# A Mamba and attention kernel whose dense Mamba layers are cut into single pieces between the maxima and attention weights, and whose weave is re-weighted

## The chip, the cores and the metric

The kernel runs on one core of a Trainium2 chip. The metric is the device time of one launch in microseconds (us), the median of several launches. The engines are TensorE (PE, matrix products), VectorE (DVE), ScalarE (ACT), GpSimd (POOL) and SyncE (SP, which only issues DMAs here). They run in parallel, each through its own list of instructions, and wait for one another on semaphores.

## What is computed

The batch has 16 elements. Each is a sequence of T = 1152 tokens of width 128: 1024 embedded image tokens and 128 text tokens. An element goes through two Mamba layers and then three attentions with a small network. Cut to what matters:

```python
h = concat(x @ W_tok + pe, txt)
u = layernorm(h)
for l in range(2):                                   # Mamba
    xin, z = split(u @ Wi)                           # 256 channels each
    xs = silu(conv4(xin) + conv_b)                   # depthwise, 4 taps
    dt, Bc, Cc = split(xs @ Wx)                      # 8, 16, 16 columns
    delta = softplus(dt @ Wdt + bdt)
    for t in tokens:                                 # 16 states per channel
        s = exp(delta * A) * s + (delta * xs) * Bc
        y = (s * Cc).sum(states)
    u = layernorm(((y + xs * D) * silu(z)) @ Wo + u)
h = h + u
# h -> layernorm, router (two experts chosen), then
# TEMPORAL attention (causal), SPATIAL attention, CROSS attention, 8 heads of 16,
# softmax(q k^T / 4) v each, then layernorm and a GELU network
```

softplus is computed as relu(v) + log(1 + e) with e = exp(-|v|), and for e below 2**-10 with e * (1 - e/2) in place of the logarithm.

## The kernel before

Everything is written as two lists of named steps, `M_ORDER` (Mamba of one element) and `A_ORDER` (attention of one element). A step has its instructions on each engine that has a part in it; every engine goes through the same merged list, so the position of a step in the list is its position on all engines. The loop body `BODY`, run 14 times, holds the attention of element b (steps marked "A"), the rest of the Mamba of element b+1 ("R") and the head of the Mamba of element b+2 ("H", up to the step `SPLIT`). Ahead of the loop stand the whole Mamba of element 0 and the head of element 1; behind it `LAST_BODY` (no head) and `EPILOGUE` (attention alone).

`beside` builds the body from nine parts of the attention. `woven(first, second)` merges two lists so that their sums of `weight(step)` grow in proportion. The parts are: *first* (layer norms, router, projections), *t_tops* (the maxima of the scores of the TEMPORAL attention), *t_exps* (its softmax weights and products with v), *s_tops* and *s_exps* (the same for SPATIAL), *turn* (projections for CROSS), *c_tops*, *c_exps*, and *end* (the network). In a tops part PE makes two heads' scores in one of two pairs of PSUM banks (step `max`, L754) and DVE reduces them (step `top`, L1187): 36 such pairs for a half of TEMPORAL, 54 for a half of the others, two halves for each attention. PE may be at most two of them ahead of DVE, since there are two bank pairs. In an exps part PE makes scores (L780), ACT takes their exponential (L966), PE multiplies with v (L798).

Mamba's steps in a layer, in order: `conv` for two halves u of the channels (24 PE instructions, in the first 3 PSUM banks, the "slot"), `silu_x` (ACT), `dbc` (PE), `dt_rows`, `bc_rest`, `bc_mid`, `bc_parts`, `dt` (PE) and `abs` (ACT: Abs, Relu, Exp) for both u, `log` (ACT), then for each u `small` (DVE), `z` (PE), `delta` (DVE), `silu_z` (ACT); then `first`, and 48 times `drive` (DVE, L1098) and `scan` (DVE, L1109; ACT, L859; POOL, L1255; PE, L597 and L673). A layer ends with `sums`, `gate` and a layer norm (`cen`, `cen_copy`, `var`, `dev`, `rstd`, `spread`, `norm`). All products of dense steps (PE) go through the one function

```python
def dense(pairs, rows=P):
    for c in range(CH):
        for i, (lhsT, rhs) in enumerate(pairs):
            x = mm(PS[0:rows, c, 0:C3], lhsT, rhs[:, c * C3:(c + 1) * C3], start=(i == 0), stop=(i == len(pairs) - 1))
    return x
```

so that a dense step is one block of 6 to 24 PE instructions (an fp32 product of 384 columns is recorded as two). The input of the next element is loaded by the step `load` into `xs`, which holds the previous element's data until its last `cen`.

## Time and profile before

| what | value |
|---|---|
| median of 3 runs | 16826.47 us (16818.27 to 16828.23) |
| the profiled execution | 16810.22 us, its span 16808.4 us |
| mean granted PE clock | 0.891 of full speed |
| busy share | PE 77%, DVE 64%, ACT 42%, POOL 18% |

The span is from the first to the last instruction. Busy time of an engine is the time in which at least one of its instructions runs. The granted clock is the share of full speed that the chip gave to PE: it is 1.0 or 0.5 (2.4 or 1.2 GHz) at any time. The 14 passes of the loop run from 800.7 to 15174.7 us, 1026.7 us each; stretches of the trace below are those of the pass of element 7, which begins at 8007 us.

### The profile page before, as it was taken

To read this page: it belongs to the slowest core of one execution; us is meant where nothing else is said; L and a number is where in the kernel's file an instruction comes from. 1 tells how busy PE (TensorE), PEld (TensorE's weight loads), DVE (VectorE), ACT (ScalarE), POOL (GpSimd) and SP (SyncE) were. 2 spreads that over 40 slices of the span, in tenths; PEclk is the share of its full clock that TensorE was granted. 3 is DMA by queue.
4 is the path that set the end of the run, shared out by engine and by line. 5 is a ranking of instruction groups with operands and counts; after the bars stand their busy time and mean duration, and the time that the engine had idled before them with its cause. 6 is when DMAs were issued, how large, how long until landed. Compare 5 with 4: busy or idle time off the path is not lost. (4 is left out here: it accounts for less than half of the span.)

```text
span 16808.4 us, 198320 instructions
## 1 busy us (share of the span) xinstructions
PE 12885.5 (77%) x62344; PEld 5574.0 (33%) x62344; DVE 10709.9 (64%) x12274; ACT 7110.8 (42%) x10099; POOL 3090.7 (18%) x2596
## 2 busy tenths in 40 slices
PE   5577777777778777787777877777777777877777
PEld 2233333333333333333333333333333333333232
DVE  6766575665756667666675656657666575666743
ACT  2234444344444434454345443444434444443434
POOL 2312221111211112111122211222111121111200
PEclk7788988989889898898889989899898888988989
DMA  1111211112111121111212111121111211112110
GB/s 39 48 39 39 58 36 39 39 34 56 39 47 33 31 54 39 47 38 30 49 39 56 39 35 40 39 58 36 41 39 32 55 39 47 34 33 51 38 39 16
DMA packets 378568, 690.30 MB, mean 41 GB/s; under 512 B 51888, under 2 KB 250544, under 8 KB 373760
## 3 DMA queue, kind: packets, MB, share of 16 engines
q1 hardware_dynamic: 377440, 676.42, 16.8%
q8 instruction: 566, 9.27, 0.2%
q14 instruction: 562, 4.60, 0.1%
HBM read 567.09 MB, written 106.46 MB: 40 GB/s over the span
## 5 line engine op out<-in xcount | busy, mean ns | idle before, releaser
L1187 DVE TENSOR_REDUCE max<-PS 128x2 f32<-128x768 f32 (+2 forms) x4608 | 3984.3, 919 | 1903.8 <-PE PS L754 1578.4
L754 PE MATMUL PS<-k_stack,big 128*128 128x512 bf16 x9216 | 3121.0, 439 | 1856.4 <-DVE max L1187 1491.6
L966 ACT ACTIVATE big<-PS 128x768 f32<-128x768 f32 (+2 forms) x4608 | 3396.9, 784 | 1522.9 <-PE PS L780 1174.1
L1255 POOL TENSOR_TENSOR ring<-ring 128x768 f32<-128x768 f32 x1536 | 2801.4, 1824 | 3240.3 <-DVE ring L1109 3076.9
L597 PE MATMUL PS<-ring,W 128*128 128x384 f32 x6144 | 2509.2, 532 | 53.3 <-POOL ring L1255 35.5
L1109 DVE TENSOR_TENSOR_SCAN ring<-ring,last 128x384 f32<-128x384 f32 x2048 | 2302.2, 1164 | 307.4 <-ACT ring L859 179.1
L780 PE MATMUL PS<-big,k_stack 128*128 128x384 bf16 (+2 forms) x9216 | 2139.4, 329 | 222.8 <-ACT big L966 108.5
L859 ACT ACTIVATE ring<-delta,a_neg 128x384 f32<-128x384 f32 x3072 | 1713.0, 608 | 1342.4 <-DVE ring L1109 1068.4
L1098 DVE TENSOR_TENSOR ring<-dx,PS 128x768 f32<-128x768 f32 x1536 | 1438.4, 936 | 1122.6 <-PE PS L673 1122.3
L754 PEld LDWEIGHTS PS<-k_stack,big 128*128 128x128 bf16 x9216 | 670.6, 102 | 4177.0 <-DVE max L1187 3427.2
L798 PE MATMUL PS<-big,v_aug 128*32 128x384 f32 (+2 forms) x18432 | 1931.4, 493 | 17.7 <-ACT big L966 17.7
L1250 POOL COPY last<-ring 128x2 f32<-128x2 f32 x1024 | 206.0, 201 | 8984.3 <-DVE ring L1109 8984.3
L597 PEld LDWEIGHTS PS<-ring,W 128*128 128x128 f32 x6144 | 1236.0, 208 | 630.0 <-issue 126.1
L780 PEld LDWEIGHTS PS<-big,k_stack 128*128 128x128 bf16 x9216 | 659.6, 98 | 2225.9 <-ACT big L966 1401.7
L673 PE MATMUL PS<-bc_parts,CB 96*128 96x384 bf16 x1504 | 529.1, 352 | 973.5 <-DVE ring L1098 915.5
L1109 DVE TENSOR_TENSOR_SCAN ring<-ring 128x384 f32<-128x384 f32 x1024 | 1136.9, 1151 | 188.4 <-ACT ring L859 161.7
L956 ACT ACTIVATE a_t<-PS 12x1024 bf16<-12x1024 f32 x192 | 121.7, 634 | 1815.8 <-PE PS L766 1815.3
L798 PEld LDWEIGHTS PS<-big,v_aug 128*32 128x32 f32 x18432 | 371.8, 109 | 786.0 <-issue 634.2
L1213 DVE TENSOR_TENSOR heads_o<-heads_o,PS 128x1024 f32<-128x1024 f32 x192 | 143.4, 748 | 738.0 <-PE PS L815 737.9
L673 PEld LDWEIGHTS PS<-bc_parts,CB 96*128 96x128 bf16 x1504 | 154.1, 102 | 1352.0 <-DVE ring L1098 1220.4
L579 PE MATMUL PS<-h_pad,conv_wi 128*128 128x384 f32 x1536 | 522.5, 497 | 9.8 <-ACT xs L882 3.9
L869 ACT ACTIVATE ring<-PS 128x1152 f32<-128x1152 f32 x48 | 54.2, 1130 | 1122.2 <-PE PS L579 1122.2
(174 smaller groups left out, 10353.5 us busy)
## 6 DMA issues: line engine op xcount, KB each, us to landing
ring<-c_dram SPq DMA_DIRECT2D x1536, 192.0 KB, 3.0
parts_dram<-parts SPq DMA_DIRECT2D x288, 288.0 KB, 2.8
k_stack<-parts_dram SPq DMA_DIRECT2D x576, 144.0 KB, 5.1
big<-parts_dram SPq DMA_DIRECT2D x576, 144.0 KB
big<-params SPq DMA_DIRECT2D x16, 3084.0 KB, 11.0
h_dram<-ring SPq DMA_DIRECT2D x16, 576.0 KB, 2.8
hA<-h_dram SPq DMA_DIRECT2D x16, 576.0 KB, 3.8
big<-zero_dram SPq DMA_DIRECT2D x32, 288.0 KB
```

The costliest lines, as they stand in the source:

```text
L579: x = mm(PS[0:rows, c, 0:C3], lhsT, rhs[:, c * C3:(c + 1) * C3], start=(i == 0), stop=(i == len(pairs) - 1))
L597: x = mm(PS[:, u, 0:C3], identf, state[:, r % RING, u, :], start=(n == 0), stop=(n == NS - 1))
L673: mm(PS[:, 2, 0:C3], pick[:, n, :], bc_parts[0:96, k * C3:(k + 1) * C3], start=True, stop=True).then_inc(S["b_bcast"], 1)
L754: x = mm(dst, q_stack[:, r, 2 * p + j, qb * P:(qb + 1) * P], k_stack[:, r, 2 * p + j, k0:k0 + WIDE], start=True, stop=not diag)
L780: x = mm(PS[:, base + j, s:C3], k_stack[:, r, h, kb * P:(kb + 1) * P], q_stack[:, r, h, qc * C3 + s:(qc + 1) * C3], start=True, stop=not diag)
L798: x = mm(PS[32 * h:32 * h + 32, VALUE, s:C3], v_aug[:, kb, 4 * (q % 2) + h, :], wts[:, (n + h // 2) % 4, h % 2, s:C3], start=(kb == 0), st ...
L859: x = A(decay[:, r % 2, u, :], delta[:, u, k * C3:(k + 1) * C3], ACT.Exp, scale=a_neg[:, col:col + 1])
L966: A(wts[:, n % 4, :, s:C3], PS[:, bank(step):bank(step) + 2, s:C3], ACT.Exp, scale=HD ** -0.5).then_inc(S[READ[step]], 1)
L1098: tt(state[:, r % RING, :, :], dx[:, :, k * C3:(k + 1) * C3], PS[:, 2, 0:C3].unsqueeze(1).broadcast_to([P, U, C3]), ALU.mult).then_inc(S[" ...
L1109: x = nc.vector.tensor_tensor_scan(state[:, r % RING, u, :], decay[:, r % 2, u, :], state[:, r % RING, u, :], 0.0 if k == 0 else last[:, u ...
L1187: reduce(max3[:, qb, 2 * p:2 * p + 2, c], PS[:, b0:b0 + 2, off:off + cols], AX.X, ALU.max).then_inc(S[READ[("max", q, i)]], 1)
L1255: add(state[:, r % RING, :, :], state[:, r % RING, :, :], c, ALU.mult).then_inc(S["out_ready"], 1)
```

## The change

It touches six things:

- **Pieces.** `conv`, `cen`, `z`, `dbc` and `dt` become several steps each: one bank of 384 columns for a piece, and half a bank (2 of the 4 taps) for `conv`. The new table `PIECES` says how many, and `dense` computes one piece.
- **Weights.** The new table `SPACE` gives each Mamba step a weight of its own, where it was 1.9 for all that are no scan or drive.
- **Where the parts stand.** The head of the Mamba is cut at other places. Behind *first* stand 5 scans alone, the last 4 of layer 1 stand alone ahead of *c_tops*. `sums`, `gate` and the norm of layer 0 move from *s_tops* to *t_exps*. Of layer 0 of the next element, everything from `dt` on moves from *c_tops* to *c_exps*; *c_exps* then holds 6 scans in place of 14, *end* 12 in place of 10. `SPLIT` is at scan 18 instead of 24.
- **Load.** The next element's tokens go to the scratch tiles `m_t1` and `bc_rest` at the begin of *c_tops*, in place of `xs` at the end of its Mamba part.
- **small.** Of its five DVE instructions one (the comparison) stays. The two that compute 1 - e/2 and (e + 1) - 1 become three on ACT (the second needs two there), the other two go to POOL.
- **delta.** DVE waits for POOL's part first.

```diff
+PIECES = dict(cen=CH, conv=2 * CH, z=CH, dbc=CH, dt=CH)
+SPACE = dict(cen=2.0, conv=1.3, z=0.65, dbc=1.3, dt=0.65, cen_copy=2.4, dev=0.6, silu_x=1.4, silu_z=1.4, dt_rows=2.5, bc_mid=1.4,
+             abs=3.5, log=2.5, affine=1.4, var=1.2, spread=1.2, emb=2.0, first=0.5, emb_add=0.6, rstd=0.8, norm=0.6,
+             bc_rest=0.6, bc_parts=0.6, small=1.0, delta=0.6, gate=0.6)
...
-    return order + [("affine", L), ("sum",)]
+    steps = []
+    for s in order + [("affine", L), ("sum",)]:
+        steps += [("chunk", s, c) for c in range(PIECES.get(s[0], 0))] or [s]
+    return steps
...
-ENTRY = place("scan", 0, 0)
-SPLIT = place("scan", 0, 24)
+HALF = place("chunk", ("dt", 0, 0), 0)
+SPLIT = place("scan", 0, 18)
...
-    order = woven(first, rest[SPLIT:place("scan", 0, 40)]) + t_tops
-    order += woven(t_exps, rest[place("scan", 0, 40):place("sums", 0)])
-    order += woven(s_tops, rest[place("sums", 0):second])
+    order = woven(first, rest[SPLIT:place("scan", 0, 34)]) + rest[place("scan", 0, 34):place("scan", 0, 39)] + t_tops
+    order += woven(t_exps, rest[place("scan", 0, 39):norm_done])
+    order += woven(s_tops, rest[norm_done:second])
     order += woven(s_exps, rest[second:place("scan", 1, 27)])
-    order += woven(turn, rest[place("scan", 1, 27):place("sums", 1)])
-    order += woven(c_tops, rest[place("sums", 1):] + head[:ENTRY])
+    order += woven(turn, rest[place("scan", 1, 27):place("scan", 1, 44)]) + rest[place("scan", 1, 44):tail - 1]
+    order += woven(c_tops, rest[tail - 1:tail] + head[:1] + rest[tail:] + head[1:HALF])
     if not next_too:
         return order + c_exps + end
-    order += woven(c_exps, head[ENTRY:place("scan", 0, 14)])
-    return order + woven(end, head[place("scan", 0, 14):SPLIT])
+    order += woven(c_exps, head[HALF:place("scan", 0, 6)])
+    return order + woven(end, head[place("scan", 0, 6):SPLIT])
...
+        tokens, texts, pe_cols = m_t1[0:FEAT, 0:IMG], m_t1[:, IMG:T], bc_rest[:, 0:IMG]
...
-                        sp.wait_ge(S["m_full"], at(em, "m_full", SLOT[("cen", L)] + 1 - PER["m_full"]))
+                        sp.wait_ge(S["y_sum"], at(em, "y_sum", 0))
...
+                        taps = range(c % 2 * TAPS // 2, (c % 2 + 1) * TAPS // 2)
...
+                    elif what == "small":
...
+                        A(m_t1, dx[:, u, :], ACT.Identity, scale=-0.5, bias=1.0)
+                        A(m_t2, dx[:, u, :], ACT.Identity, bias=1.0).then_inc(S["one_plus"], 1)
+                        act.wait_ge(S["one_plus"], at(em, "one_plus", 2 * l + u + 1))
+                        A(m_t2, m_t2, ACT.Identity, bias=w("minus")).then_inc(S["small_in"], 1)
...
-                        ts(e_small, e, SMALL_E, None, ALU.is_lt)
-                        ts(m_t1, e, -0.5, 1.0, ALU.mult, ALU.add)
-                        m_step(ts(m_t2, e, 1.0, 1.0, ALU.add, ALU.subtract))
-                        tt(m_t1, m_t1, e, ALU.mult)
-                        m_step(tt(m_t2, m_t2, e, ALU.subtract))
+                        m_step(ts(e_small, dx[:, u, :], SMALL_E, None, ALU.is_lt))
                     elif what == "delta":
...
+                        dve.wait_ge(S["small_ready"], at(em, "small_ready", 2 * l + u + 1))
...
+                    elif what == "small":
+                        l, u = step[1:]
+                        pool.wait_ge(S["small_in"], at(em, "small_in", 2 * l + u + 1))
+                        add(m_t1, m_t1, dx[:, u, :], ALU.mult)
+                        add(m_t2, m_t2, dx[:, u, :], ALU.subtract).then_inc(S["small_ready"], 1)
```

The first place is PE's list in the loop body, in *c_tops*, where the convolution of the next element begins (L579 and L592 are the dense products, L754 and L786 the score products of one `max`, REGISTER_ALU the computation of a semaphore's target). Before:

```order
L754 MATMUL PS<-k_stack,big 128x512 x2
L639 REGISTER_ALU
L579 MATMUL PS<-h_pad,conv_wi 128x384 x12
L746 REGISTER_ALU
L754 MATMUL PS<-k_stack,big 128x512 x2
```

And of the changed kernel:

```order
L786 MATMUL PS<-k_stack,big 128x512 x2
L659 REGISTER_ALU
L592 MATMUL PS<-h_pad,conv_wi 128x384 x2
L778 REGISTER_ALU
L786 MATMUL PS<-k_stack,big 128x512 x2
L778 REGISTER_ALU
L786 MATMUL PS<-k_stack,big 128x512 x2
L592 MATMUL PS<-h_pad,conv_wi 128x384 x2
```

Where all twelve products of one `conv` stood between two maxima, two stand there now, and two to four maxima follow before the next two.

The second place is ACT's list in *c_exps* (L966 and L1010 are the exponentials of the attention, L859 the decays of a scan, L944, L945 and L947 ACT's part of `small`, L1000 a copy of the turned maxima). Before:

```order
L966 ACTIVATE big<-PS 128x768
L918 REGISTER_ALU
L859 ACTIVATE ring<-delta,a_neg 128x384 x2
L963 REGISTER_ALU
L965 REGISTER_ALU
L966 ACTIVATE big<-PS 128x768
```

And of the changed kernel:

```order
L1010 ACTIVATE big<-PS 128x768
L939 REGISTER_ALU
L943 REGISTER_ALU
L944 ACTIVATE ring<-dx 128x1152
L945 ACTIVATE ring<-dx 128x1152
L947 ACTIVATE ring<-ring,W 128x1152
```

Between two exponentials stood nothing but the two decays of a scan; now `abs`, `log`, `small` and `silu_z` with their full rows of 1152 columns stand there too, with seven ACT_TABLE_LOAD in this part of ACT's list where there was none.

The third place is DVE's list at the end of *first* (L1178 and L1216 write v, L1098 and L1136 are the drive of a scan, L1109 and L1147 the scan, L1187 the first maximum, L1156 a gate). Before:

```order
L1178 TENSOR_TENSOR v_aug<-PS,chosen 128x8x16
L1095 REGISTER_ALU
L1098 TENSOR_TENSOR ring<-dx,PS 128x768
L1185 REGISTER_ALU
L1187 TENSOR_REDUCE max3<-PS 128x2
```

And of the changed kernel:

```order
L1216 TENSOR_TENSOR v_aug<-PS,chosen 128x8x16
L1156 TENSOR_TENSOR xs<-PS,zs 128x2x384
L1145 REGISTER_ALU
L1147 SCALAR_TENSOR_TENSOR ring<-ring,last 128x384 x2
L1133 REGISTER_ALU
L1136 TENSOR_TENSOR ring<-dx,PS 128x768
L1145 REGISTER_ALU
L1147 SCALAR_TENSOR_TENSOR ring<-ring,last 128x384 x2
```

Behind the last write of v one drive stood before the first maximum; now a gate and five pairs of scan and drive stand there.

## Rows read from the trace of the kernel before

**Rows 1.** The page: busy time of each engine and its share of the span.

```profile
PE 12885.5 (77%) x62344; PEld 5574.0 (33%) x62344; DVE 10709.9 (64%) x12274; ACT 7110.8 (42%) x10099; POOL 3090.7 (18%) x2596
```

**Rows 2.** Windows of element 7's pass: *t_exps*, *s_tops*, *c_tops*, *c_exps*.

```profile
core 0: us, PE busy (x) PEld busy (x) DVE busy (x) ACT busy (x) POOL busy (x), PEclk, DMA share, GB/s
8175.00:8258.00 83.00, 75.66 (x592) 32.49 (x591) 29.69 (x32) 61.24 (x98) 14.51 (x8) 0.98 0.26 56
8258.00:8432.00 174.00, 128.72 (x449) 50.65 (x447) 129.65 (x155) 34.98 (x35) 0.00 (x0) 0.88 0.09 15
...
8652.00:8841.00 189.00, 130.32 (x420) 50.92 (x418) 127.25 (x155) 35.30 (x35) 4.41 (x2) 0.82 0.04 12
8841.00:8962.00 121.00, 113.19 (x757) 38.33 (x757) 43.48 (x48) 97.64 (x143) 28.06 (x28) 0.99 0.08 23
```

**Rows 3.** Windows without a head: *c_tops*, *c_exps* of LAST_BODY, *s_tops* of EPILOGUE.

```profile
15823.00:15937.00 114.00, 80.72 (x291) 22.54 (x290) 99.51 (x126) 9.13 (x11) 4.41 (x2) 0.97 0.02 6
15937.00:16037.00 100.00, 94.00 (x687) 26.26 (x687) 2.06 (x4) 83.52 (x116) 0.00 (x0) 0.98 0.01 2
...
16305.00:16418.00 113.00, 79.51 (x302) 22.90 (x300) 101.58 (x127) 4.52 (x7) 0.00 (x0) 0.97 0.11 15
```

**Rows 4.** Timeline of DVE in *c_tops*: start, duration, instruction, idle time before it.

```profile
8669.59 5.28 DVE L1187 TENSOR_REDUCE max<-PS 128x2 f32<-128x768 f32 x6 [5.21 <-PE PS L754]
...
8708.45 0.96 DVE L1187 TENSOR_REDUCE max<-PS 128x2 f32<-128x768 f32 x1 [12.60 <-PE PS L754]
...
8723.84 1.82 DVE L1187 TENSOR_REDUCE max<-PS 128x2 f32<-128x768 f32 x2 [1.33 <-PE PS L754]
...
8757.77 5.28 DVE L1187 TENSOR_REDUCE max<-PS 128x2 f32<-128x768 f32 x6 [7.15 <-PE PS L754]
```

**Rows 5.** Groups of PE's instructions in *c_tops*.

```profile
L579 PE MATMUL PS<-h_pad,conv_wi 128*128 128x384 f32 x48 | 15.8, 485 | 0.0
...
L626 PE MATMUL PS<-W,ring 128*128 128x1 f32 x36 | 4.1, 245 | 0.0
...
L611 PE MATMUL PS<-xs,W 29*128 29x384 f32 (+1 forms) x6 | 3.8, 797 | 8.9 <-DMA xs<-params 8.9
```

**Rows 6.** Groups of the whole span, each shape apart: DVE's parts of `small` and `delta`.

```profile
L1085 DVE COPY_PREDICATED ring<-ring 128x1152 f32<-128x1152 uint8 x64 | 92.0, 1438 | 10.0 <-DVE ring L1083 9.9
...
L1078 DVE TENSOR_TENSOR ring<-ring,dx 128x1152 f32<-128x1152 f32 x64 | 86.9, 1358 | 2.2
...
L1076 DVE TENSOR_SCALAR ring<-dx 128x1152 f32<-128x1152 f32 x64 | 48.2, 752 | 0.0
```

**Rows 7.** Timeline of ACT in *c_tops*: `abs`, `log`, `silu_z`.

```profile
8788.48 1.22 ACT L900 ACTIVATE ring<-PS,W 128x1152 f32<-128x1152 f32 x1 [2.90 <-PE PS L579]
...
8791.88 1.28 ACT L908 ACT_TABLE_LOAD   x1
8793.18 2.22 ACT L908 ACTIVATE ring<-dx 128x1152 f32<-128x1152 f32 x2
...
8807.89 1.13 ACT L886 ACTIVATE zs<-PS 128x1152 f32<-128x1152 f32 x1
```

**Rows 8.** Timelines: scans alone (DVE), first maximum of *t_tops* (DVE, PE), scores in *c_tops* (PE).

```profile
413.61 0.92 DVE L1098 TENSOR_TENSOR ring<-dx,PS 128x768 f32<-128x768 f32 x1
...
417.58 0.92 DVE L1098 TENSOR_TENSOR ring<-dx,PS 128x768 f32<-128x768 f32 x1
...
8109.29 0.42 DVE L1187 TENSOR_REDUCE max<-PS 128x2 f32<-128x256 f32 x1 [14.47 <-PE PS L757]
...
8108.00 0.61 PE L754 MATMUL PS<-k_stack,big 128*128 128x512 bf16 x1 [15.95 <-DMA big<-parts_dram]
...
8757.14 1.03 PE L754 MATMUL PS<-k_stack,big 128*128 128x512 bf16 x4
```

**Rows 9.** Timeline of POOL in *c_tops*: its sum of two tiles.

```profile
8691.26 2.61 POOL L1258 TENSOR_TENSOR ring<-h,h_pad 128x1152 f32<-128x1152 f32 x1 [35.93 <-ACT h_pad L878]
```

More of the change, by code:

```diff
@@ L575, in program, with dense @@
             def program(order, elements):
-                def dense(pairs, rows=P):
-                    for c in range(CH):
-                        for i, (lhsT, rhs) in enumerate(pairs):
-                            x = mm(PS[0:rows, c, 0:C3], lhsT, rhs[:, c * C3:(c + 1) * C3], start=(i == 0), stop=(i == len(pairs) - 1))
+                def dense(pairs, c, rows=P, steps=None):
+                    for i, (lhsT, rhs) in enumerate(pairs):
+                        if steps is not None and i not in steps:
+                            continue
+                        x = mm(PS[0:rows, c, 0:C3], lhsT, rhs[:, c * C3:(c + 1) * C3], start=(i == 0), stop=(i == len(pairs) - 1))
                     return x
@@ L1339, in pack @@
     parts["masks"] = masks
+    parts["minus"] = np.full((P, 1), -1.0, np.float32)
     parts["eps"] = np.full((P, 1), EPS, np.float32)
```

80 lines of the change are left out of this document (52 added, 28 removed).

## The prediction, written before the changed kernel was run

> **What bounds the kernel now.** I read the page first: no engine is near 100% of the span (PE 77%, DVE 64%) [rows 1]. So the bound changes inside a pass, and I cut one pass into the stretches of its nine parts by the ends of the maxima and the reads, and asked for the windows [rows 2]. The reader is to see two kinds of stretch. In *t_exps* and *c_exps* PE is busy 75.66 of 83 us and 113.19 of 121 us: PE is the bound. In *s_tops* (174 us) and *c_tops* (189 us) PE is busy 128.72 and 130.32 us, DVE 129.65 and 127.25 us: neither is the bound, each waits some 45 to 60 us for the other. These two are 35% of the pass. The same parts without dense Mamba work take 113 us (*s_tops*) and, with the end of layer 1 only, 114 us (*c_tops*), with DVE busy 101.58 and 99.51 us [rows 3].
>
> Where the waits come from is in DVE's timeline [rows 4]. A `conv` is 24 instructions, by the group 15.8 us for 48 [rows 5], so 7.9 us at full clock or 0.33 us each. The maximum behind it waited 7.15 us. The `cen` ahead (18 instructions, 5.9 us) cost 5.21 us, a `var` (half of 4.1 us, 2.06 us) 1.33 us. In all three the wait is the block's PE time less 0.75 us, what DVE has in hand. The largest, 12.60 us, is the load: PE stood 8.9 us until the tokens had landed in `xs` [rows 4, 5].
>
> **The change, term by term, for one pass.** "Stall" is DVE's wait in a tops part.
>
> *Pieces.* A piece of `conv` or `dbc` is 4 instructions, 1.32 us, its stall 1.32 - 0.75 = 0.57 us, provided that PE is two maxima ahead again when it comes. Two maxima stand between most pieces at the least. PE makes two in 1.03 us (at 8757.14 [rows 8]), with a piece 2.35 us; DVE takes 0.87 us for one (5.28 us for 6 [rows 4]), with the stall 1.74 + 0.57 = 2.31 us, so PE is just back in time. So a `conv` costs 3.4 us where it cost 7.15, `dbc` (12 instructions, 4 us) 1.7 us where 3.25 stood; pieces of `dt`, `z` and the first `cen` (0.66 us) are under 0.75 us and cost nothing: the maxima hide them, and without those they cost their 0.66 us.
>
> *c_tops.* DVE loses `small` and `delta` of layer 0. For one u that is 3 x 0.75 + 2 x 1.36 for `small` and 1.44 + 3 x 1.36 for `delta` (the four plain products of two tiles are alike) [rows 6], 10.5 us, so 21 us for both: DVE's work is 127.25 - 21 = 106.3 us. Its waits: 14.5 us in the part with the end of layer 1 only (114 - 99.51 [rows 3]), less 1.5 us for `cen` in three pieces; then of the head `emb` 1.2 us (3.8 us were at half clock, no wait for the load any more), `var` and `spread` 2.8 us, `conv` 6.8 us, `dbc` 1.7 us. That is 25.5 us. For the pieces of `conv` that stand together around a `turn`, and for stretches at half clock, where a piece takes twice its time, I add 4 us. Sum 136 us, against 189: **-53 us**.
>
> *s_tops.* DVE loses 2 x (2 x 0.75 + 2 x 1.36) = 8.4 us of `small` and some 3 us of the moved gate and norm: 129.65 - 11.4 = 118.3 us. Its waits: those of the attention alone, 113 - 101.58 = 11.4 us [rows 3], the pieces of `conv` and `dbc` 8.5 us, and 2 us for the waits behind `silu_x`. Sum 140 us, against 174: **-34 us**.
>
> *t_exps.* PE is the bound, and gets one scan more and `sums`, `cen`, `var`, `spread`: 1.6 + 2.6 + 5.9 + 2.1 + 2.2 = 14.4 us (0.33 us an instruction [rows 5]; a scan has four and one of half the size, `sums` eight). ACT gets two more table loads. **+16 us**; between 13 (some fits into the 7 us in which PE idles) and 20.
>
> *c_exps.* Eight scans leave. Fourteen had made it 121 instead of 100 us, so they are worth 12 us. `dt` and `z` come, 24 instructions, 7.9 us of PE. ACT gets bursts: twice `abs` (2 x 1.22 + 1.15), `log` (1.28 + 2.22 + 1.28 for the way back), twice `small` (3 x 1.15; the logarithms show 1.1 to 1.15 us for a full row), twice `silu_z` (1.13 between two loads of 1.28) [rows 7], one load at the start: 28 us in eight bursts. The eight scans take 9 us of decays along, so ACT rises from 97.64 to about 116 us; PE falls to 107 (eight scans of 1.6 us less, 7.9 more). Exponentials and products go hand in hand, so PE stands when a burst outlasts what it has in hand, which is two scores ahead and two products, some 2 us. That leaves about 13 us. Bounds: all bursts covered, -4 us; none covered, +24 us. I take **+9 us**.
>
> Table loads are where a rule speaks against the change. In the trace a load of 1.28 us at 8791.88 is followed by the logarithm at 8793.18 [rows 7], so a switch costs 1.30 us. The Trainium skill (ScalarE: Activation LUTs, What ACT_TABLE_LOAD costs) adds a drain of about 1.38 us to each switch. By the rule the seven loads would cost *c_exps* some 10 us more; the trace shows no such drain, and I leave it out.
>
> *first.* Five more pairs of scan and drive. Alone one takes 3.97 us (417.58 - 413.61 [rows 8]), all 20 us. They stand where DVE waited 14.47 us, since PE waited 15.95 us for the DMAs of the stacks [rows 8]. **+5.5 us**. The cover is that wait: without it they would cost 20. What they make late is only the first maximum; the DMAs are issued ahead of them.
>
> *end.* Two more scans. At the 21 us for 14 of *c_exps* that is **+3 us**. *s_exps* and *turn* hold the same scans; **0**.
>
> *POOL and the chain of `small`.* POOL's add of two tiles takes 2.61 us [rows 9], two of them 5.2 us, where DVE took 2.7. From `small` on ACT to the end of `delta` it is 3.5 + 5.2 + 5.5 + waits, 14.5 us. In *c_exps* twelve exponentials and a `silu_z` stand between ACT's two `small`, 12 us and more, which with `small` itself (3.5 us) covers it by a microsecond. In the tops DVE stands at `delta` if POOL is late; there too the distance (12 us from `log`) is about the need. Counted at nothing, at most 5 us a pass.
>
> **Sum.** -53 - 34 + 16 + 9 + 5.5 + 3 = -53.5 us a pass, 14 passes: -749 us. LAST_BODY: 5.5 + 16 - 34 - 1.5 = -14 us. Prologue: `SPLIT` is six scans earlier, -24 us; in its three layer heads nothing covers `small`: the first one (3.5 + 5.2 us) now stands behind `log`, the second is 4 us longer, 13 us a head, +39 us. EPILOGUE unchanged. Together -748 us from the profiled execution's own 16810 us: 16062. The median of the runs shown is 16 us above it; I predict **16075 us**, -4.5%.
>
> **Rivals.**
>
> *A: pieces still cost their whole time* (the distance between them is too short, or the clock is low where they stand). For: 0.57 us rests on PE being two maxima ahead each time, and 36% of *c_tops* ran at half clock (0.82 [rows 2]). Against: PE needs less than DVE for two maxima. Price: 48 pieces in both parts at 0.7 us, 34 us a pass: -20 us instead of -54, total about 16550 us.
>
> *B: c_exps pays for all of ACT's bursts and for the chain.* For: ACT at 116 us is then above PE, with both over 85% busy; the distance of 12 exponentials is close to the need. Against: bursts are spread out. Price: +24 and 5 us instead of +9, so -34 us a pass: 16360 us.
>
> *C, the other side: PE runs the tops parts at 1.2 GHz.* The clock stood at 0.88 and 0.82 there [rows 2], and it was low for single stretches behind idle times of PE. Smaller pieces mean more short idle times in place of few long ones. Taking PE's busy time times the clock, it has 128.72 x 0.88 - 13 = 100 and 130.32 x 0.82 - 8 = 99 us of work at full clock. All at half clock, 200 and 198 us, more than now: +35 us in place of -87, the pass +68 us, total about 17780 us. It decides when the two parts together save less than the other terms' 33 us, at a low clock in 66% of their time (199 x 1.66 = 330 us against 363 now less 33); now it is 24% and 36%. Against: DVE's long blocks without maxima, behind which PE idled, leave *c_tops*, and PE's share of busy time in *c_tops* rises from 0.69 to about 0.79. The Trainium skill (TensorE: Matmul & The Clock Gate, A second HAM failure mode: psum-queue depth-cycling) tells of frequent micro-idles that make the clock swing; the profile of before has such swings, but behind waits of several microseconds.
>
> *D: no change*, since what the tops save is paid back in *t_exps*, *c_exps* and *first*: their cost would have to be 87 us instead of 33. Nothing in the rows gives that.
>
> **How the numbers follow.** My forecast 0.62 (15900 to 16250: tops 6 us either way each, *c_exps* -4 to +18, *t_exps* 13 to 20); B 0.13; A 0.14; C 0.04; D 0.02; more than forecast, under 15900, 0.05. The range reaches from the forecast's low end to between B and A: 15880 to 16440. A measurement of this kernel tells 0.2% (34 us) from no change: faster 0.94, same 0.02, slower 0.04.
>
> **What the profile after would show.** *c_tops* near 136 and *s_tops* near 140 us with no wait of 7 or 12 us in DVE's timeline, but many of 0.4 to 0.8; *t_exps* near 99, *c_exps* near 130 with ACT busier than PE; no 15 us wait for the stacks at the first maximum. Wrong would make me: waits of over 1.3 us behind each piece (A), ACT idle at `small` or PE idle over 25 us in *c_exps* (B), a clock under 0.7 in the tops (C), or DVE standing at `delta` for POOL.

## The result, and the profile after

The changed kernel takes 16524.07 us (median of 3 runs, 16507.94 to 16550.82) against 16826.47: a ratio of 0.9829, 95% interval 0.9816 to 0.9842. It is faster, by 1.7% where 4.5% were forecast, and lies outside the range. The profiled execution has a span of 16549.0 us; it is the slowest of the three, while that of before lies 16 us below its median, so the two profiles lie 259 us apart where the medians lie 302. The page of after, which answers to [rows 1]:

```profile
PE 12888.9 (78%) x62344; PEld 5670.4 (34%) x62344; DVE 10516.2 (64%) x12018; ACT 7449.8 (45%) x10376; POOL 3484.6 (21%) x2724
```

The shares hardly differ; the answer is in the parts again. The windows of element 7's pass are now, in this order, *first*, *t_exps*, *s_tops*, *c_tops*, *c_exps* (columns as in [rows 2]):

```profile
7865.00:7982.00 117.00, 71.35 (x237) 45.01 (x238) 87.44 (x103) 42.65 (x65) 43.47 (x35) 0.76 0.49 119
8047.00:8153.00 106.00, 94.31 (x660) 46.37 (x658) 35.48 (x41) 67.84 (x105) 16.36 (x9) 0.94 0.20 46
8153.00:8299.00 146.00, 109.62 (x385) 42.32 (x383) 119.48 (x142) 37.36 (x36) 10.88 (x4) 0.88 0.10 18
8521.00:8654.00 133.00, 105.80 (x394) 43.04 (x393) 105.88 (x136) 15.89 (x16) 4.41 (x2) 0.93 0.03 11
8654.00:8806.00 152.00, 126.71 (x745) 38.34 (x743) 34.95 (x36) 120.04 (x155) 22.48 (x16) 0.86 0.04 13
```

The same parts as means over the 14 passes, cut at the same marks (ends of maxima and of reads) in both traces, against the terms of the sum:

| part | before | after | change | forecast |
|---|---|---|---|---|
| *first* | 102.6 | 116.5 | +13.9 | +5.5 |
| *t_tops* | 65.8 | 65.1 | -0.7 | 0 |
| *t_exps* | 83.9 | 105.8 | +21.9 | +16 |
| *s_tops* | 175.1 | 144.4 | -30.7 | -34 |
| *s_exps*, *turn* | 220.5 | 222.7 | +2.2 | 0 |
| *c_tops* | 190.8 | 132.5 | -58.3 | -53 |
| *c_exps* | 121.8 | 152.4 | **+30.6** | **+9** |
| *end* | 62.0 | 63.5 | +1.5 | +3 |
| pass | 1026.7 | 1007.3 | -19.4 | -53.5 |

Some 4 us a pass, between the end of *end* and the mark at which *first* is counted from, stand in no part.

The prologue is 15.3 us longer (forecast 39 - 24 = 15) and LAST_BODY 4.1 us shorter (forecast 14). The tops parts did what was forecast; the loop gained 19.4 us a pass instead of 53.5, and 21.6 of the missing 34 us are in *c_exps*.

**The tops parts.** DVE's timeline in *c_tops*, which answers to [rows 4]; 1.34 us is the wait behind a piece of `cen` (six products), 0.69 us that behind a piece of `conv` (four, 0.57 in the forecast):

```profile
8536.54 3.55 DVE L1225 TENSOR_REDUCE max<-PS 128x2 f32<-128x768 f32 x4 [1.34 <-PE PS L786]
8541.43 7.01 DVE L1225 TENSOR_REDUCE max<-PS 128x2 f32<-128x768 f32 x8 [1.34 <-PE PS L786]
...
8619.47 1.82 DVE L1225 TENSOR_REDUCE max<-PS 128x2 f32<-128x768 f32 x2 [0.69 <-PE PS L786]
```

The group of the maxima in *c_tops*, of before and then of after, has the sum of its waits as the first number behind the bar:

```profile
L1187 DVE TENSOR_REDUCE max<-PS 128x2 f32<-128x768 f32 x108 | 96.8, 951 | 61.5 <-PE PS L754 61.3
```

```profile
L1225 DVE TENSOR_REDUCE max<-PS 128x2 f32<-128x768 f32 x108 | 96.5, 950 | 26.4 <-PE PS L786 26.3
```

No wait of 7 or 12 us is left (the largest are 3.43 and 4.01 us, where pieces stand together around a `turn`, as forecast), DVE's work is 105.88 us (forecast 106.3) and its waits 26.4 us (25.5, and 4 kept in reserve).

**Where c_exps went.** Of the 152 us PE is busy 126.71 at a clock of 0.86, which is 109.0 us of work at full clock (forecast 107), and idle 25.3 (forecast 21 to 23: 8 before and 13 to 15 of bursts). What the sum lacks is 126.7 - 109.0 = 17.7 us: PE ran slower. Before, the clock was 0.99 there [rows 2]. It fell at two kinds of place. First the start: two windows of 17 us each, from the end of *c_tops* on, and then the same start before the change:

```profile
8651.80:8668.90 17.10, 14.91 (x46) 3.48 (x46) 3.53 (x10) 9.41 (x11) 0.00 (x0) 0.50 0.01 3
8668.90:8686.00 17.10, 13.05 (x88) 3.95 (x88) 0.65 (x1) 14.31 (x18) 0.00 (x0) 1.00 0.00 1
```

```profile
8840.00:8857.00 17.00, 14.13 (x90) 3.66 (x90) 9.82 (x13) 13.06 (x19) 6.02 (x6) 0.90 0.07 24
```

At half clock PE is busy 14.91 us with 46 products; in the next 17 us it makes 88. The first 17 us hold the three pieces of `dt` of one half u (each is two products of 0.82 us, weights with 8 rows). As a mean over the passes the clock of the first 17 us was 0.82 before and is 0.58 now. Then PE's timeline, its waits of over 2 us behind the start, all for ACT:

```profile
8686.32 0.82 PE L812 MATMUL PS<-big,k_stack 128*128 128x384 bf16 x2 [3.42 <-ACT big L1010]
8700.97 0.82 PE L812 MATMUL PS<-big,k_stack 128*128 128x384 bf16 x2 [4.85 <-ACT big L1010]
8725.18 0.82 PE L812 MATMUL PS<-big,k_stack 128*128 128x384 bf16 x2 [3.69 <-ACT big L1010]
8733.97 0.50 PE L812 MATMUL PS<-big,k_stack 128*128 128x384 bf16 x2 [2.12 <-ACT big L1010]
8748.20 1.52 PE L812 MATMUL PS<-big,k_stack 128*128 128x384 bf16 x4 [3.15 <-ACT big L1010]
```

What ACT does before each is in its own timeline; ahead of 8700.97 it is `log` between two table loads:

```profile
8695.28 1.28 ACT L952 ACT_TABLE_LOAD   x1
8696.58 2.21 ACT L952 ACTIVATE ring<-dx 128x1152 f32<-128x1152 f32 x2
8698.81 1.28 ACT L1010 ACT_TABLE_LOAD   x1
8700.10 1.51 ACT L1010 ACTIVATE big<-PS 128x768 f32<-128x768 f32 x2
```

Two score products behind such a wait take 0.82 us where they take 0.50 behind the shortest of them (at 8733.97): there PE is at half clock. In this pass the clock fell to 0.50 with each of the four waits of over 3 us, for 3.4 to 6.8 us, and once more, for 3.4 us, behind a wait of 1.97. So a long burst costs PE's timeline twice, in the wait and in the slow stretch behind it.

**first.** The waits at its end, and the DMA that ended the longest (transfers in the queue, their size and the median us to landing):

```profile
POOL ring L1293 <- DMA ring<-c_dram: 14.8, 1, 14.8
...
PE PS L705 <- POOL ring L1293: 12.5, 1, 12.5
```

```profile
7963.77 15.61 SPq L514 DMA_DIRECT2D ring<-c_dram  x6
```

```profile
ring<-c_dram SPq DMA_DIRECT2D x6, 192.0 KB, 11.6
```

The rows of C for the scans (`c_dram`) stand in SP's list behind the stacks. SP came to them at 7963.77, and they landed 11.6 us after their issue (the median of the six). POOL waited 14.8 us for the first of them (14.1 us as a mean over the passes), PE waited for POOL, and DVE stood 9.58 us before its next drive: of the scans meant to lie in the wait for the stacks [rows 8] the last stood still for most of that wait.

### The profile page after: what moved, and what is told of

Read it like the earlier page. It is cut to its first block and busy times, and to the rows that moved or that the text cites. A ratio compares the mean times of both kernels' runs of the same rounds, so it can differ in the third digit from the quotient of the medians.

```text
span 16549.0 us, 198560 instructions
## 1 busy us (share of the span) xinstructions
PE 12888.9 (78%) x62344; PEld 5670.4 (34%) x62344; DVE 10516.2 (64%) x12018; ACT 7449.8 (45%) x10376; POOL 3484.6 (21%) x2724
## 5 line engine op out<-in xcount | busy, mean ns | idle before, releaser
L1010 ACT ACTIVATE big<-PS 128x768 f32<-128x768 f32 (+2 forms) x4608 | 3403.4, 784 | 1693.2 <-PE PS L812 1254.8
L786 PE MATMUL PS<-k_stack,big 128*128 128x512 bf16 x9216 | 2881.4, 409 | 1186.8 <-DVE max L1225 1074.9
L812 PE MATMUL PS<-big,k_stack 128*128 128x384 bf16 (+2 forms) x9216 | 2207.5, 340 | 575.1 <-ACT big L1010 438.9
L610 PE MATMUL PS<-ring,W 128*128 128x384 f32 x6144 | 2589.8, 546 | 40.8 <-DVE ring L1136 26.7
L1147 DVE TENSOR_TENSOR_SCAN ring<-ring,last 128x384 f32<-128x384 f32 x2048 | 2324.9, 1175 | 286.2 <-ACT ring L891 135.5
L830 PE MATMUL PS<-big,v_aug 128*32 128x384 f32 (+2 forms) x18432 | 2019.7, 513 | 11.4 <-ACT big L1010 9.7
L1136 DVE TENSOR_TENSOR ring<-dx,PS 128x768 f32<-128x768 f32 x1536 | 1436.7, 935 | 819.9 <-PE PS L705 712.2
L786 PEld LDWEIGHTS PS<-k_stack,big 128*128 128x128 bf16 x9216 | 690.6, 100 | 3262.3 <-DVE max L1225 2710.9
L1147 DVE TENSOR_TENSOR_SCAN ring<-ring 128x384 f32<-128x384 f32 x1024 | 1180.6, 1193 | 180.8 <-ACT ring L891 147.3
L1297 POOL TENSOR_TENSOR ring<-ring,dx 128x1152 f32<-128x1152 f32 x64 | 167.6, 2618 | 5159.5 <-ACT ring L947 5159.5
L1000 ACT ACTIVATE a_t<-PS 12x1024 bf16<-12x1024 f32 x192 | 122.1, 636 | 1980.8 <-PE PS L798 1980.3
L1121 DVE TENSOR_TENSOR ring<-ring 128x1152 f32<-128x1152 f32 x64 | 86.6, 1353 | 948.2 <-POOL ring L1298 948.2
## 6 DMA issues: line engine op xcount, KB each, us to landing
big<-params SPq DMA_DIRECT2D x16, 3084.0 KB, 11.9
```

The costliest lines, as they stand in the source:

```text
L610: x = mm(PS[:, u, 0:C3], identf, state[:, r % RING, u, :], start=(n == 0), stop=(n == NS - 1))
L786: x = mm(dst, q_stack[:, r, 2 * p + j, qb * P:(qb + 1) * P], k_stack[:, r, 2 * p + j, k0:k0 + WIDE], start=True, stop=not diag)
L812: x = mm(PS[:, base + j, s:C3], k_stack[:, r, h, kb * P:(kb + 1) * P], q_stack[:, r, h, qc * C3 + s:(qc + 1) * C3], start=True, stop=not diag)
L830: x = mm(PS[32 * h:32 * h + 32, VALUE, s:C3], v_aug[:, kb, 4 * (q % 2) + h, :], wts[:, (n + h // 2) % 4, h % 2, s:C3], start=(kb == 0), st ...
L1010: A(wts[:, n % 4, :, s:C3], PS[:, bank(step):bank(step) + 2, s:C3], ACT.Exp, scale=HD ** -0.5).then_inc(S[READ[step]], 1)
L1136: tt(state[:, r % RING, :, :], dx[:, :, k * C3:(k + 1) * C3], PS[:, 2, 0:C3].unsqueeze(1).broadcast_to([P, U, C3]), ALU.mult).then_inc(S[" ...
```

## The experiments

Twelve kernels, all on the changed one unless said otherwise. Means over the 14 passes in us; "start" is the time ahead of the loop. Where one execution was measured (all but before, after, e5, e10 and e12), "time" is that one. The three executions of the changed kernel lie 43 us apart, 3 us a pass, so a single total within some 40 us of another does not tell two kernels apart.

| kernel | time | start | *first* | *t_exps* | *s_tops* | *c_tops* | *c_exps* | *end* | pass |
|---|---|---|---|---|---|---|---|---|---|
| before | 16826.47 | 800.7 | 102.6 | 83.9 | 175.1 | 190.8 | 121.8 | 62.0 | 1026.7 |
| after | 16524.07 | 816.0 | 116.5 | 105.8 | 144.4 | 132.5 | 152.4 | 63.5 | 1007.3 |
| e1 half layer back | 16504.48 | 814.3 | 115.6 | 105.9 | 144.3 | 164.5 | 117.9 | 63.5 | 1003.8 |
| e2 21 scans woven | 16529.67 | 815.2 | 114.6 | 106.0 | 143.7 | 133.0 | 152.5 | 63.6 | 1006.1 |
| e3 small on DVE | 16543.23 | 774.8 | 115.3 | 106.0 | 152.9 | 132.4 | 145.6 | 64.0 | 1009.0 |
| e4 bursts split | 16526.11 | 815.0 | 116.0 | 105.9 | 144.4 | 132.2 | 149.7 | 63.8 | 1005.6 |
| e5 old cuts | 16437.33 | 799.2 | 105.0 | 83.9 | 165.5 | 166.7 | 124.2 | 59.4 | 1000.7 |
| e6 no loads | 16393.82 | 814.6 | 115.4 | 106.4 | 143.5 | 131.9 | 143.2 | 63.4 | 996.1 |
| e7 half at log | 16406.78 | 814.5 | 114.1 | 105.9 | 143.6 | 142.0 | 137.9 | 61.2 | 996.6 |
| e8 first back | 16669.48 | 838.9 | 105.6 | 98.7 | 144.3 | 132.2 | 158.4 | 83.1 | 1015.1 |
| e9 + small(0) on DVE | 16328.09 | 788.3 | 115.0 | 106.1 | 143.7 | 143.6 | 131.4 | 61.8 | 993.6 |
| e10 + norm back | 16308.66 | 787.3 | 115.4 | 84.2 | 162.1 | 141.8 | 129.5 | 63.3 | 991.5 |
| e11 whole blocks | 16840.80 | 815.7 | 115.6 | 106.3 | 154.8 | 141.3 | 153.3 | 64.1 | 1027.2 |
| e12 + none alone | 16289.33 | 786.5 | 106.3 | 90.7 | 162.8 | 141.7 | 130.1 | 62.9 | 990.4 |

Each expectation numbers its own theories. In those on *c_exps* (e1, e3, e4, e6, e7) theory 1 is that ACT's bursts make PE stand, theory 3 (e6, e7) that the slow start of *c_exps* does it; in e1, e5 and e10 theory 2 is that dense work costs its time wherever it stands, in e3 that DVE's standing at `delta` for POOL does it, and in e4 that it is the amount of ACT's work, not the length of its bursts.

**e1, the half layer back.** Everything of layer 0 from `dt` to `silu_z` stands in *c_tops* again.

```diff
-HALF = place("chunk", ("dt", 0, 0), 0)
+HALF = place("scan", 0, 0)
-    order += woven(c_exps, head[HALF:place("scan", 0, 6)])
-    return order + woven(end, head[place("scan", 0, 6):SPLIT])
+    order += woven(c_exps, head[HALF:place("scan", 0, 8)])
+    return order + woven(end, head[place("scan", 0, 8):SPLIT])
```

> The second half of layer 0 (from dt on) goes back to c_tops; c_exps holds 8 scans and nothing else of Mamba, end 10. The changed kernel has 152 us in c_exps, 132.5 in c_tops, 1007 a pass. Theory 1 (ACT's bursts of full rows let PE stand, the clock falls behind that, and the products then run at half clock): c_exps falls to about 113 us (101 alone and 1.5 for each scan) with PE's clock back at 0.98 or more, c_tops rises by 12 to 16 us, the pass falls by about 25 us, the total to 16180. Theory 2 (the half layer costs its work wherever it stands): c_tops rises by 30 us or more, the total stays within 100 us of the changed kernel's 16524.

*c_exps* fell by 34.5 us, with two scans more in it; its clock is back at 0.95. But *c_tops* rose by 32. That is theory 2. So moving the half layer, which the forecast valued at 21 us of DVE work and more in *c_tops*, brought nothing on balance: the pass without the move is 3.5 us shorter, no more than executions of one kernel differ by. DVE's timeline in *c_tops* shows the price there: it stands for POOL's part of `small`, and PE, without a free bank until the first maximum behind `delta`, stands 9.36 us. The three fences are DVE's timeline, PE's, and the windows of *c_tops* and *c_exps*.

```profile
8643.04 1.36 DVE L1121 TENSOR_TENSOR ring<-ring 128x1152 f32<-128x1152 f32 x1 [3.70 <-POOL ring L1298]
```

```profile
8649.79 1.90 PE L786 MATMUL PS<-k_stack,big 128*128 128x512 bf16 x4 [9.36 <-DVE max L1225]
```

```profile
8506.00:8669.00 163.00, 122.33 (x412) 51.21 (x417) 120.93 (x147) 40.21 (x38) 13.82 (x6) 0.82 0.04 14
8669.00:8787.00 118.00, 108.17 (x733) 34.19 (x733) 26.21 (x30) 94.09 (x135) 16.22 (x17) 0.95 0.05 13
```

**e2, 21 scans woven.** Scans 34 to 38 are woven into *first* instead of standing behind it.

```diff
-    order = woven(first, rest[SPLIT:place("scan", 0, 34)]) + rest[place("scan", 0, 34):place("scan", 0, 39)] + t_tops
+    order = woven(first, rest[SPLIT:place("scan", 0, 39)]) + t_tops
```

> Nothing but the five scans behind first is moved: all 21 are woven into first. The changed kernel has 116.5 us there. Theory 1 (the loads of c for the last scans stand behind the stacks in SP's list and behind their transfers, so that POOL, PE and the first maximum wait for them): their loads come ahead of the stacks, the waits of POOL for c_dram of some 15 us go, and first takes about 110 us (79 alone, 1.5 for each scan). Theory 2 (DVE's scans cost 4 us each where they do not lie in the wait for the stacks): first takes 122 us.

*first* fell by 1.9 us only, between the 110 and the 122 us of the two theories. The group of POOL's products with the rows of C shows what the weaving did:

```profile
L1293 POOL TENSOR_TENSOR ring<-ring 128x768 f32<-128x768 f32 x21 | 40.3, 1919 | 18.8 <-DVE ring L1147 12.3 <-DMA ring<-c_dram 5.1 <-POOL last L1288 0.3
```

The long wait for the rows of C is gone (over the passes 5.4 us in all, where it was 14.1), and PE waits 14.1 us for the stacks again. *first* is hardly shorter for it. So neither that the scans stand alone nor that their rows come late is the main cost; that they are in *first* is.

**e3, small on DVE.** All four `small` are computed by DVE's five instructions as before the change; ACT and POOL have no part in it.

> small stands wholly on DVE again as before the change; all else is as in the changed kernel. Theory 1 (bursts on ACT): two of eight bursts of c_exps go, it falls from 152 to about 143 us; s_tops rises by 6 to 8 us. Theory 2 (the longer chain of small over ACT and POOL, at which DVE stands up to 47 us in c_exps): c_exps falls to 130 us or less.

*c_exps* fell by 6.8 us for two bursts of ACT (6.7 us of its busy time), *s_tops* rose by 8.5 (forecast for the move: 8.4), and the start fell by 41.2 us: the 39 us that the chain ACT, POOL, DVE costs in the three heads of the prologue, where nothing covers it. The total is a wash. DVE waiting for POOL at `delta` is no cause in *c_exps*: with the wait gone the part fell by no more than the bursts are worth.

**e4, bursts split.** `abs` and `small` are three steps of one activation each, with exponentials between them; the work is the same.

```diff
-PIECES = dict(cen=CH, conv=2 * CH, z=CH, dbc=CH, dt=CH)
+PIECES = dict(cen=CH, conv=2 * CH, z=CH, dbc=CH, dt=CH, abs=3, small=3)
...
```

> abs and small are three steps each, one ACT instruction of a full row in each, woven between the exponentials: the same work on every engine in shorter bursts. Theory 1: four of the eight bursts of c_exps are then covered by what PE has in hand; PE's idle time there falls from 25 to about 17 us, its clock rises from 0.86 to 0.92, c_exps falls from 152 to about 138 us, the pass by about as much, the total to 16330. Theory 2 (it is the amount of ACT's work, 120 us busy of 152, that sets the time): c_exps stays at 150 us or more.

*c_exps* fell by 2.7 us only, to 149.7, where theory 1 said 138 and theory 2, the amount of ACT's work, 150 or more. The waits of over 3 us that are left in PE's timeline stand behind `log` and the two `silu_z`, which have table loads and were not split:

```profile
8682.36 1.52 PE L812 MATMUL PS<-big,k_stack 128*128 128x384 bf16 x4 [4.23 <-ACT big L1019]
8708.13 0.50 PE L812 MATMUL PS<-big,k_stack 128*128 128x384 bf16 x2 [3.69 <-ACT big L1019]
8736.89 0.82 PE L812 MATMUL PS<-big,k_stack 128*128 128x384 bf16 x2 [3.69 <-ACT big L1019]
```

PE's idle time in the part is 24.2 us (150 - 125.83) and hardly less than before the split, so it is not the length of `abs` and `small` that makes PE stand; e9 shows that their amount counts. The slow start was there as well, which theory 1 had left out.

**e5, old cuts.** Every cut between the parts as before the change, `small` on DVE; of the change the pieces with their weights and the early load are left.

```diff
-HALF = place("chunk", ("dt", 0, 0), 0)
-SPLIT = place("scan", 0, 18)
+HALF = place("scan", 0, 0)
+SPLIT = place("scan", 0, 24)
...
```

> All cuts between the parts as before the change, and small on DVE as before; of the change only the pieces with their weights and the early load are left. Theory 1 (my terms for the pieces and the load are right; what failed is c_exps with the half layer, and first): c_tops 190.8 to about 155 us (DVE's 127 us of work and the 27 us of waits that the changed kernel has there), s_tops 175 to about 158, all other parts as before (first 103, t_exps 84, c_exps 122). The pass 972 to 980 us, total about 16130 us, faster than the changed kernel. Theory 2 (dense work costs its time wherever it stands, since PE and the clock bound the pass as a whole): the pass as in the changed kernel, 1003 to 1010 us, total about 16530; c_tops then stays over 175 us.

The median of 4 runs is 16437.33 us, ratio 0.9783 (0.9767 to 0.9800): faster than the changed kernel. Pieces, weights and load bring 26 us a pass alone, and all that the change moves gives 6.6 us of it back. Neither expectation was met: the total lies between theory 2's 16530 and theory 1's 16130, with *c_tops* at 167 and not 155 us. The window shows where: DVE's work is 128.39 us, as theory 1 had it, so it is the waits that are 38 us and not 27. PE runs at 0.82. That the waits come of `small` and `delta`, blocks of DVE during which PE has no free bank, is argued from e1's timeline.

```profile
8443.00:8611.00 168.00, 124.91 (x417) 51.24 (x415) 128.39 (x156) 33.39 (x32) 4.41 (x2) 0.82 0.04 13
```

**e6, no loads.** In layer 0 the logarithm and the silu of z are replaced by plain copies, which need no table.

```diff
-                        A(thirds(zs[:, u, :]), slot(), ACT.Silu).then_inc(S["m_read"], 1)
+                        A(thirds(zs[:, u, :]), slot(), ACT.Silu if l else ACT.Identity).then_inc(S["m_read"], 1)
...
-                            x = A(logs[u], dx[:, u, :], ACT.Ln, bias=1.0)
+                            x = A(logs[u], dx[:, u, :], ACT.Ln if l else ACT.Identity, bias=1.0)
```

> Left out of layer 0: the logarithm and the silu of z are computed as plain copies (Identity), which need no table, so the six table loads in c_exps around them go; the number of instructions is otherwise the same. Theory 1 (ACT's bursts make PE stand, and the clock falls behind the stands): the three largest stands of PE in c_exps (4.9, 3.7 and 3.2 us) shrink to about 1 us, the clock rises from 0.86 to 0.90 or more, and c_exps falls from 152 to about 140 us, total about 16360. Theory 3 (c_exps pays for PE's pieces of dt and z and for the half clock in its first 17 us, the loads matter little): c_exps 148 or more.

*c_exps* fell by 9.2 us, three quarters of what theory 1 said; theory 3's bound of 148 is refuted. In the pass of element 7 ACT's busy time fell by 8.6 us, PE's idle time from 25.3 to 17.9 and its busy time by 4.6, with the clock at 0.90 (0.88 as a mean over the passes):

```profile
8569.00:8709.00 140.00, 122.09 (x747) 38.21 (x746) 34.51 (x35) 111.45 (x150) 22.62 (x17) 0.90 0.04 14
```

**e7, half at log.** `dt` and `abs` of layer 0 go back to *c_tops*, the rest of the half layer stays.

```diff
-HALF = place("chunk", ("dt", 0, 0), 0)
+HALF = place("log", 0)
```

> dt and abs of layer 0 go back from c_exps to c_tops; log, small, z, delta and silu_z stay in c_exps. Theory 3 (the pieces of dt, which have 8 rows, among scores that wait for ACT bring the first 17 us of c_exps to half clock): those 17 us run at full clock, c_exps falls by 14 to 18 us to about 137 us, c_tops rises by 6 us at most, the pass by -8 to -12 us, total about 16390. Theory 1 (only bursts count): c_exps falls by the two bursts of abs, 4 to 5 us each without the clock, so to 143 to 148; c_tops rises by 6, total about 16500.

*c_exps* fell by 14.5 us, as theory 3 said and more than the 4 to 9 us of theory 1, and *c_tops* rose by 9.5, more than either said. The first 17 us of *c_exps* of this kernel, and the whole part:

```profile
8587.00:8604.00 17.00, 10.52 (x64) 2.41 (x64) 2.03 (x8) 14.59 (x17) 0.00 (x0) 0.80 0.00 0
...
8589.00:8726.00 137.00, 111.98 (x728) 35.42 (x729) 33.22 (x34) 110.07 (x147) 22.52 (x17) 0.91 0.05 14
```

The clock there is 0.80 instead of 0.50, not full as theory 3 had it, and PE makes 64 products in 10.52 us. The edit is worth about half of the excess. It took away work of both engines at once, so it doesn't tell the pieces of `dt` from the `abs`.

**e8, first back.** `SPLIT` at scan 24, *first* with 16 scans, none alone; 9 scans in *c_exps*, 15 in *end*.

> SPLIT back at scan 24 and no scans alone behind first, which again has 16 scans (24 to 39); c_exps gets 9 scans in place of 6, end 15 in place of 12. Theory 1 (the five scans and their C rows behind the stacks are what made first longer): first 116.5 to 103 us, t_exps 104, c_exps and end longer by the 1.5 to 2 us that a scan costs there, 5 us each: the pass -5 us, total about 16470 with a prologue 24 us longer. Rival (a scan costs 2.5 to 3 us wherever it is put): the pass +-1 us, total about 16550.

*first* fell by 10.9 us to 105.6 and *t_exps* by 7.1, but *end* rose by 19.6 us: 6.5 us for each of its three scans, more than one takes alone (3.97 us [rows 8]). The total is far from both expectations. PE is busy 64.86 us there at a clock of 0.84 (after: 53.73 at 0.92), so the slow clock has a small part in it (2 us of the 19.6 as a mean); the work of the scans is 6 us and PE's idle time 11. What makes *end* so dear beyond 12 scans stays open.

```profile
8867.00:8953.00 86.00, 64.86 (x239) 43.35 (x239) 54.75 (x58) 46.71 (x62) 33.23 (x31) 0.84 0.14 42
```

**e9, small of layer 0 on DVE**, on top of e7. In layer 1, where `small` stands among the maxima, it stays on ACT and POOL.

```diff
...
-                        m_step(ts(e_small, dx[:, u, :], SMALL_E, None, ALU.is_lt))
+                        if l:
+                            m_step(ts(e_small, e, SMALL_E, None, ALU.is_lt))
+                        else:
...
+                            m_step(tt(m_t2, m_t2, e, ALU.subtract))
...
```

> The kernel with dt and abs back in c_tops, and small of layer 0 back on DVE (that of layer 1, which stands in s_tops among the maxima, stays on ACT and POOL). By the terms measured so far: c_exps loses two of its six bursts, 137.9 to about 131 us, s_tops stays at 144, c_tops at 142; the prologue loses two of the three layer heads' 13 us. Total 16407 - 7 x 14 - 26, about 16285 us. Rival (the bursts left, log and silu_z, set c_exps, since the table loads stand there): c_exps 136 or more, total about 16370.

*c_exps* 137.9 to 131.4 and the start 26.2 us shorter, as expected; the pass fell by 3 us instead of 7, since the other parts of this kernel came out 3.5 us longer. The total lies midway between the two expectations.

**e10, the norm back**, on top of e9: `sums`, gate and norm of layer 0 stand in *s_tops* again.

```diff
-    norm_done, second, tail = place("affine", 1), place("scan", 1, 0), place("sums", 1) + 1
+    norm_done, second, tail = place("sums", 0), place("scan", 1, 0), place("sums", 1) + 1
```

> The same kernel, and sums, gate and norm of layer 0 back from t_exps to s_tops. Theory 1 (dense work costs its full PE time in an exps part where PE is the bound, and in s_tops only the little that DVE waits longer): t_exps 106 to about 88 us, s_tops 144 to about 154, the pass -8 us against the kernel without this edit, total about 16170 us. Theory 2 (it costs the same on either side): the pass within 2 us, total as that kernel's.

*t_exps* fell by 21.9 us and *s_tops* rose by 18.4, *s_exps* by 2.6: -2.1 us a pass on balance, which the executions (16285.65 to 16335.56) don't tell from nothing. Theory 2 is nearer. In *s_tops* this work costs 18 us and not 10. Median of 4 runs 16308.66 us, ratio 0.9709 (0.9692 to 0.9725).

```profile
7911.00:7995.00 84.00, 76.89 (x597) 33.93 (x595) 33.15 (x35) 61.97 (x100) 16.35 (x9) 0.98 0.26 58
7995.00:8160.00 165.00, 126.40 (x447) 53.27 (x445) 127.12 (x147) 40.12 (x39) 10.89 (x4) 0.85 0.09 16
```

**e11, whole blocks.** The changed kernel with all its moves, but the pieces of a dense step always together.

```diff
             at[i] += 1
+            while i and order[-1][1][0] == "chunk" and at[1] < len(second) and second[at[1]][1][:2] == order[-1][1][:2]:
+                order.append(second[at[1]])
+                done[i] += weight(order[-1][1])
+                at[i] += 1
```

> The changed kernel with all its cuts, small and load, but the pieces of one dense step always stand together, as one block between two maxima or weights. Theory 1 (a piece's stall is smaller than a block's by what DVE has in hand each time): c_tops 132.5 to about 146 us, s_tops 144.4 to about 155, total about 16850 us. Theory 2 (with the load early and DVE relieved, the pieces themselves bring little): c_tops and s_tops rise by less than 8 us together, total under 16640.

The pass is 1027.2 us, that of the kernel before. *s_tops* rose by 10.4 and *c_tops* by 8.8 us, much as theory 1 said: the pieces are worth 20 us a pass, as much as the whole change gained. What the early load, the weights and the moves do cancels out among them. DVE's timeline in *c_tops* shows the old waits, those of `conv` at the old 7.15:

```profile
8756.76 7.01 DVE L1229 TENSOR_REDUCE max<-PS 128x2 f32<-128x768 f32 x8 [6.87 <-PE PS L790]
8776.91 10.47 DVE L1229 TENSOR_REDUCE max<-PS 128x2 f32<-128x768 f32 x12 [7.15 <-PE PS L790]
```

**e12, none alone**, on top of e10: scans 35 to 38 move from *first* to *t_exps*.

```diff
-    order = woven(first, rest[SPLIT:place("scan", 0, 34)]) + rest[place("scan", 0, 34):place("scan", 0, 39)] + t_tops
+    order = woven(first, rest[SPLIT:place("scan", 0, 35)]) + t_tops
-    order += woven(t_exps, rest[place("scan", 0, 39):norm_done])
+    order += woven(t_exps, rest[place("scan", 0, 35):norm_done])
```

> The kernel with dt and abs in c_tops, small of layer 0 on DVE and the norm in s_tops, and now scans 35 to 38 moved from first into t_exps, so that no scan stands alone behind first (17 scans woven in first, 13 in t_exps). Theory 1 (the alone scans and their C rows, which land late behind the stacks, cost more than a scan's work): first 115.4 to about 106 us; in t_exps each of the four scans costs its 1.6 us of PE work and some waits, 84 to about 92 us; the pass -1 to -3 us, total about 16280 us. Rival (a scan costs the same 2.5 us at either place): first 106, t_exps 94, total 16310. Against me: t_exps over 98, since ACT and DVE chains of the scans get too dense there.

*first* fell by 9.1 us and *t_exps* rose by 6.5, 1.6 us a scan, its bare PE work, as theory 1 said. Median of 5 runs 16289.33 us (16257.89 to 16300.77), ratio 0.9691 (0.9678 to 0.9704): the lowest median here, though its interval overlaps that of e10, and nearly twice the gain of the change.

## Why the prediction was wrong

**c_exps, the step that failed.** The step is "Exponentials and products go hand in hand, so PE stands when a burst outlasts what it has in hand [...] Bounds: all bursts covered, -4 us; none covered, +24 us. I take +9 us". Its work was right within 2 us (109.0 us against 107) and its waits within 2 to 4 (25.3 idle against 21 to 23). What it put at nothing, without a word, is the clock: PE was to run as fast between the waits as before (0.99). It ran at 0.86, 18 us more, so that even the upper bound was too low. As means over the passes, with PE's work as its busy time times the clock granted at each moment:

| kernel | *c_exps* | PE's work | PE idle | lost to the clock | ACT busy |
|---|---|---|---|---|---|
| before | 121.8 | 111.4 | 8.0 | 2.5 | 97.8 |
| after | 152.4 | 107.6 | 25.4 | 19.4 | 119.9 |
| e1 half layer back | 117.9 | 103.0 | 10.0 | 4.9 | 93.6 |
| e6 no loads | 143.2 | 108.1 | 18.4 | 16.7 | 111.2 |
| e7 half at log | 137.9 | 102.6 | 24.9 | 10.4 | 110.1 |
| e9 + small(0) on DVE | 131.4 | 102.7 | 19.6 | 9.1 | 103.6 |

The +30.6 us are 4 us less of work, 17 more of idle time and 17 more of clock. e1 shows that it is the half layer: without it the part is at 117.9 us. The single edits took 14.5 us (`dt` and `abs`, e7), then 6.5 (two `small`, e9), and 9.2 on the changed kernel (the loads with their functions, e6); in e7 what fell was the clock's part and the work, not the idle time. Read from ACT's side the same rows say: each us taken from ACT's busy time shortened the part by about one (6.7 and 6.8 us in e3, 8.7 and 9.2 in e6, 6.5 and 6.5 in e9). So the forecast of 130 us, with ACT busy for 116 of them, left ACT 14 us to wait for PE, where it had waited 24 before the change and waits 33 after it. Whether the slow clock lengthens the part by its 17 us or mostly takes time that PE would have spent waiting for ACT stays open: no kernel here changed the one without the other.

**Rivals.** B named the right part and engine at too small a price: its +24 us has no clock in it either, and the chain of `small`, which it counts with the bursts, costs nothing in *c_exps* (e3). A came within 30 us of the result (16550), but by luck: the waits behind pieces are those of the forecast. C, the clock, was weighed only for the tops parts, and there it went up instead, in *c_tops* from 0.81 to 0.93 (means over the passes), as the argument against C said. The same loss came in *c_exps*, where no rival looked. D, which had the savings paid back in the other parts, was thought to lack any ground; of the 89 us saved in the tops 70 were paid back. The Trainium skill (TensorE: Matmul & The Clock Gate, A second HAM failure mode: psum-queue depth-cycling) tells of frequent micro-idles; here the slow stretches stand behind waits of 3 to 5 us, one of them behind 1.97 us, and at the start of the part.

**Tops: right.** -58.3 and -30.7 against -53 and -34. But the value of single moves was not what the terms suggest: e1 and e10 show that what left *c_tops* and *s_tops* cost as much where it came in, and e11 that the 20 us of the pieces are as much as the whole gain.

**t_exps: +21.9 against +16.** PE's work rose from 74.5 to 87.6 us at full clock (means over the passes), 13.1 where the sum has 14.4. The rest is PE's idle time, 7.3 to 11.7 us, and again the clock, 0.98 to 0.94.

**first: +13.9 against +5.5.** The step "They stand where DVE waited 14.47 us" failed: the wait covered far less than it was to. "The DMAs are issued ahead of them" was true of the stacks and not of the rows of C, for which POOL stood 14.1 us a pass instead. But e2, in which that wait is mostly gone and the one for the stacks is back, is only 1.9 us shorter. With the 16 scans of before *first* takes 105.6 us in e8, so the five scans cost 10.9 us as they stand and 9.0 woven, 1.8 to 2.2 us each. The other 3 us of the 13.9 are there without the five scans too (e5, e8) and were not looked into. That the rows come late because of the stacks' data in the queue is argued from their 11.6 us to landing, and whether scans behind the stacks would lie in the wait if their rows were issued ahead stays open; no kernel here did that.

**Prologue, POOL: right.** +15.3 us as summed, and e3, which undoes it, gave 41 us back where 39 were counted. In *c_exps* DVE's standing at `delta` costs nothing; back in *c_tops* (e1) it costs 3.7 us once. LAST_BODY gained 4 us instead of 14: its *first* is 11.9 us longer and its *t_exps* 23.0, against 5.5 and 16, while its *s_tops* (-34.6) and *c_tops* (-2.4) are as forecast.

**Table loads.** The trace after has the switch at 1.30 us once more (8695.28 to 8696.58). The drain of 1.38 us that the Trainium skill (ScalarE: Activation LUTs, What ACT_TABLE_LOAD costs) adds does not appear between the load and the activation, nor ahead of the load back (8698.79 to 8698.81). The loads cost the part about their own time: e6 took 8.6 us of busy time from ACT, 7.7 of them loads, and 9.2 us from the part.
